# Scores of two heads interleaved, and a second router that reads x directly

**Trace summary.** The page is one execution under the profiler, slowest core; times in us unless marked ns, Lnnn a source line. Parts: engine busy times, 40 slices in busy tenths (PEclk is TensorE's granted clock), DMA queues, the critical chain, the costliest instruction groups (busy, mean ns, idle before and its releaser), DMA issues.

```text
span 672.6 us, 20757 instructions
## 1 busy us (share of the span) xinstructions
PE 650.3 (97%) x7436; PEld 565.4 (84%) x7436; DVE 428.0 (64%) x996; ACT 452.6 (67%) x1149; POOL 300.3 (45%) x220
## 2 busy tenths in 40 slices
PE   8999998999899999999999999999999999999994
PEld 5557676888899999988999898758999999999994
DVE  6699666578797666565644459886975444444442
ACT  3567878454798877777756478727986665566661
POOL 1004436447156545545563313312565555555542
PEclk9689999999999999999999999889999999999998
DMA  8809203180798577998967299755654454544532
GB/s 288 316 18 301 59 28 98 23 310 28 257 270 179 109 176 188 210 255 198 210 129 109 35 355 385 265 196 131 132 80 81 74 81 79 72 84 72 77 54 31
DMA packets 106713, 101.64 MB, mean 151 GB/s; under 512 B 53019, under 2 KB 92069, under 8 KB 105718
## 3 DMA queue, kind: packets, MB, share of 16 engines
q1 hardware_dynamic: 91110, 79.21, 39.8%
q0 software_dynamic: 14976, 20.58, 19.7%
q10 hardware_dynamic: 528, 0.52, 0.2%
HBM read 62.74 MB, written 26.26 MB: 132 GB/s over the span
## 4 chain that ended last, share of the span: by engine, by line
PE 85%; DVE 5%; POOL 4%; ACT 2%; issue 2%; DMA 1%; SPq 1%; POOLq 0%; DVEq 0%; ACTq 0%
PE bank L1334 10%; PE bank L1336 10%; PE bank L1335 10%; PE bank L1347 10%; PE bank L1348 10%; PE bank L1349 10%; PE bank L1457 2%; POOL weights L863 2%; PE bank L1034 2%; PE bank L979 1%; PE bank L1036 1%; PE bank L1035 1%; PE bank L1217 1%; PE bank L1198 1%; PE bank L1115 1%
## 5 line engine op out<-in xcount | busy, mean ns | idle before, releaser
L1710 ACT ACTIVATE work<-bank,b_cols 128x128 f32<-128x128 f32 x624 | 178.5, 385 | 129.4 <-PE bank L1336 129.0
L1334 PE MATMUL bank<-x_arena,weights 128*128 128x128 f16 x1248 | 213.1, 219 | 1.6 <-issue 1.5
L1335 PE MATMUL bank<-x_arena,weights 128*128 128x128 f16 x1248 | 213.1, 219 | 0.0
L1336 PE MATMUL bank<-x_arena,weights 128*128 128x128 f16 x1248 | 213.1, 219 | 0.0
L2206 DVE TENSOR_TENSOR work<-work 128x512 f16<-128x512 f32 x156 | 100.9, 688 | 148.1 <-ACT work L1718 144.3
L1347 PE MATMUL bank<-weights,work 128*128 x624 | 170.2, 273 | 1.4 <-issue 1.1
L1349 PE MATMUL bank<-weights,work 128*128 x624 | 170.1, 273 | 0.0
L1348 PE MATMUL bank<-weights,work 128*128 x624 | 170.1, 273 | 0.0
L1334 PEld LDWEIGHTS bank<-x_arena,weights 128*128 x1248 | 122.1, 98 | 2.8 <-issue 1.8
L1335 PEld LDWEIGHTS bank<-x_arena,weights 128*128 x1248 | 122.1, 98 | 0.8
L1336 PEld LDWEIGHTS bank<-x_arena,weights 128*128 x1248 | 122.1, 98 | 0.0
(11 more groups left out here) (246 smaller groups left out, 1074.7 us busy)
## 6 DMA issues: line engine op xcount, KB each, us to landing
weights<-in_L_ffn_W SPq DMA_DIRECT2D x76, 256.0 KB, 6.4
raw<-in_L_ffn_W SPq DMA_DIRECT2D x44, 256.0 KB, 3.9
split_dram<-row_arena SPq DMA_DIRECT2D x12, 512.0 KB, 5.8
weights<-split_dram SPq DMA_DIRECT2D x3, 2048.0 KB, 16.3
token_rows<-row_arena SPq DMA_DIRECT2D x1, 2072.0 KB, 7.8
weights<-in_L_ffn_sW SPq DMA_DIRECT2D x8, 256.0 KB, 6.9
x_sum<-x_arena SPq DMA_DIRECT2D x4, 512.0 KB, 4.1
x_arena<-in_L_ffn_b SPq DMA_DIRECT2D x2, 1024.0 KB, 6.8
```

The source lines that it names most:

```text
L1334: nc.tensor.matmul(o, w1_at[f][c][0].block(), hi, start=c == 0, stop=False)
L1335: nc.tensor.matmul(o, w1_at[f][c][0].block(), lo, start=False, stop=False)
L1336: m = nc.tensor.matmul(o, w1_at[f][c][1].block(), hi, start=False, stop=c == DC - 1)
L1710: m = nc.scalar.activation(hid[:, k, f * P:f * P + P], h_ps[k][half][:, g * P:g * P + P], ACT.Gelu, bias=b1_cols[n][:, f, bass.ds(e, 1)], ...
```

**Starting point.**

| what | value |
|---|---|
| median of three runs | 672.0 us |
| span of the profiled execution | 672.6 us |
| TensorE busy, share of the span | 97% |
| VectorE, ScalarE, GpSimd busy | 64%, 67%, 45% |
| chain that ended last, share on TensorE | 85% |
| mean granted TensorE clock, 80 to 100 us | 1.00 |
| mean granted TensorE clock, 420 to 440 us and 440 to 460 us | 0.91 and 0.91 |
| first expert matmul of the second feed-forward stage starts at | 456.48 us |

**Computes.**

```python
x = x + tanh(g_xattn[0]) * L0_xattn(layernorm(x), ctx, ctx, ...)   # 16 heads, sigmoid scores
x = x + tanh(g_ffn[0])   * L0_ffn(layernorm(x), ...)               # routed experts and a shared expert
x = x + tanh(g_xattn[1]) * L1_xattn(ctx, layernorm(x), ...)
x = x + tanh(g_ffn[1])   * L1_ffn(layernorm(x), ...)

# L1_ffn, the second router:
logits = x_flat @ Wr                     # x_flat is the normalised x, Wr is 256 x 8
w, ind = top_k(logits, 2)
w = softmax(w)
out = sum over the two experts e of w_e * (gelu(x_flat @ W1[e] + b1[e]) @ W2[e] + b2[e])

# L0_xattn:
scores = sigmoid(einsum('blhd,bshd->bhls', q, k))
o = einsum('bhls,bshd->blhd', scores, v)
```

**Modification.** The scores of heads h and h+1 are issued together, each of the three products for both heads before the next; this holds for all batches (before, from head number 22 on, two heads were issued one after the other without a wait between). The waits and the PSUM banks follow. The second router's columns are centred once (their mean over the 256 inputs is taken off, with a small product on TensorE and one VectorE operation in the first router), its logits come from x as updated by the attention, without norm, and the reciprocal deviation is multiplied onto the difference of the two best logits. The search runs once over 16 tiles. The low halves of batches 1 and 2 move from VectorE to GpSimd, and ScalarE's and TensorE's orders change.

```diff
-            def scores(b, h):
+            def score_pair(b, h):
                 n = HP * b + h
                 if n == HP + 2:
                     pe.wait_ge(x_updated, TB - 1)
-                if n == PAIRED_FROM + 1:
+                if n == PAIRED_FROM:
                     pe.wait_ge(q_ready, B)
-                if n > 2 * HP and not (n >= PAIRED_FROM and n % 2):
+                if HP + 2 <= n < 2 * HP:
+                    pe.wait_ge(prob_done, n - 1)
+                elif n:
                     pe.wait_ge(prob_done, n)
-                elif n > 2 * HP:
-                    pe.wait_ge(prob_done, n - 1)
-                elif n > HP + 2:
-                    pe.wait_ge(prob_done, n - 2)
-                elif n >= 2:
-                    pe.wait_ge(prob_done, n - 1)
-                c, g = h // 4, 32 * (h % 4)
-                m = product_of_pairs(scores_ps(n)[:, :], [k_pair[g:g + 32, l, c, b, :] for l in range(2)],
-                                     [q_pair[b % 2][g:g + 32, l, c, :] for l in range(2)], True, True)
-                m.then_inc(score_done, 1)
+                for i, (lk, lq) in enumerate(((0, 0), (0, 1), (1, 0))):
+                    for j in range(2):
+                        c, g = (h + j) // 4, 32 * ((h + j) % 4)
+                        m = nc.tensor.matmul(scores_ps(n + j)[:, :], k_pair[g:g + 32, lk, c, b, :], q_pair[b % 2][g:g + 32, lq, c, :],
+                                             start=i == 0, stop=i == 2)
+                        if i == 2:
+                            m.then_inc(score_done, 1)
...
+            for c in range(DC):
+                m = nc.tensor.matmul(gate_sums_ps, minus_half[:, 0:1].broadcast_to([P, P]), gate_cols[:, 1, c, :], start=c == 0, stop=c == DC - 1)
+            m.then_inc(gate_sums_done, 1)
...
             def router_turn1(b, h):
...
-                if h == 0 and b:
-                    keep_clock(tp_ps[0], 2)
-                if (b, h) == (B - 1, 1):
-                    pe.wait_ge(last_half, 1)
-                else:
-                    pe.wait_ge(router_ln_done, half_no(b, h))
+                pe.wait_ge(x_updated, TT + TB * b + 2 * h + 2)
                 for c in range(DC):
                     for t in range(2):
-                        m = nc.tensor.transpose(half_ps(h)[:, c, t * P:t * P + P], router_xln[b][:, 2 * h + t, c * P:c * P + P], ident)
+                        m = nc.tensor.transpose(half_ps(h)[:, c, t * P:t * P + P], x_sb[:, TB * b + 2 * h + t, c * P:c * P + P], ident)
...
+            for h in range(2):
+                router_turn1(0, h)
             for b in range(B):
                 for h in range(2):
-                    router_turn1(b, h)
-                for h in range(2):
                     router_logits1(b, h)
+                    if b < B - 1:
+                        router_turn1(b + 1, h)
...
+            keep_clock(bank[7], 10)
+            router_counts(1, 0, TT)
             rows_low(B - 1)
-            router_counts(1, 0, TT - TB)
-            keep_clock(bank[6], 3)
-            router_counts(1, TT - TB, TT)
-            keep_clock(bank[6], 24)
+            keep_clock(bank[6], 20)
             row_table(1)
...
-            for b in range(B):
-                halves(norm_router, b)
-                if b == 0:
-                    halves(attended_squares, 3)
-                    nc.scalar.activation(minus_ident, ident, ACT.Copy, scale=-1.0)
-                if b == 2:
-                    router_high(b)
-                halves(router_read_out, b)
-                if b != 2:
-                    router_high(b)
-            weights_of_experts(1, 0, TT - TB)
+            halves(norm_router, 0)
+            halves(attended_squares, 3)
+            nc.scalar.activation(minus_ident, ident, ACT.Copy, scale=-1.0)
+            halves(router_read_out, 0)
+            router_high(0)
+            halves(router_read_out, 1)
+            norm_router(1, 0)
+            halves(router_read_out, 2)
+            norm_router(1, 1)
+            halves(router_read_out, 3)
+            router_high(1)
+            halves(norm_router, 2)
+            router_high(2)
+            norm_router(3, 0)
+            router_high(3)
             nc.scalar.activation(rows_wide, ...)
             nc.scalar.activation(tiles_wide, ...)
             nc.scalar.activation(token16, cst("token"), ACT.Copy)
-            weights_of_experts(1, TT - TB, TT)
+            weights_of_experts(1, 0, TT)
...
+            def centred_gate():
+                dve.wait_ge(gate_sums_done, 1)
+                V.scalar_tensor_tensor(gate_cols[:, 1, :, :], gate_sums_ps.unsqueeze(1).broadcast_to([P, DC, E]), 1.0 / P, gate_cols[:, 1, :, :], ALU.mult, ALU.add)
...
             last_norm()
-            router_low(1)
-            router_low(2)
-            pick_experts(1, 0, TT - TB)
-            pick_experts(1, TT - TB, TT)
-            row_words_of(1, 0, TT - TB)
-            row_words_of(1, TT - TB, TT)
+            pick_experts(1, 0, TT)
+            row_words_of(1, 0, TT)
             place_rows(1)
```

More of the change, by code:

```diff
@@ L265, in scores_ps @@
                 return s_ps[n % 2]
-            return bank[1] if n >= PAIRED_FROM and n % 2 else s_ps[0]
+            return s_ps[0] if n % 2 == 0 else bank[1 if n == 2 * HP + 1 or n >= PAIRED_FROM else 5]
         def o_ps(b, c):
@@ L280, in build @@
         vsum_ps = bank[7][:, 0:DC * B]
+        gate_sums_ps = bank[1][:, 0:E]
         turned_ps = (bank[0], bank[1], bank[7], bank[3])
@@ L287, in logits1_ps @@
         def logits1_ps(i):
-            return bank[6][:, i * E:TT * E] if i < TT - TB else bank[2][:, (i - TT + TB) * E:TB * E]
+            return bank[6][:, i * E:TT * E]
         counts_ps = [bank[k][:, 0:(TT + 1) * E] for k in (4, 7)]
@@ L382, in build @@
         turn_taken = sem("turn_taken")
+        gate_sums_done = sem("gate_sums_done")
         half_picked, weight_picked = per_layer("half_picked"), per_layer("weight_picked")
@@ L694, in store_rows @@
             def store_rows(n, first, end):
-                sp.wait_ge(words_ready, n + 1 + first // (TT - TB))
+                sp.wait_ge(words_ready, n + 1)
                 sp.wait_ge(rows_lo, (B - 1) * (n + 1))
@@ L819, in _ @@
             store_rows(1, TT - TB, TT)
+            sp.wait_ge(router_tp_done, 2 * B)
             sp.wait_ge(router_ln_done, 2 * B - 1)
@@ L949, in _ @@
                 mid_roots(i, count + 1)
-                if i == norm1(2, B - 2):
-                    pool.wait_ge(shift_ready, B - 1)
-                    router_rows_low(0)
+            for b in range(B - 1):
+                router_rows_low(b)
             first_rows(1)
@@ L1145, in router_counts @@
             def router_counts(n, first, end):
-                pe.wait_ge(picked_ready, n + 1 + first // (TT - TB))
+                pe.wait_ge(picked_ready, n + 1)
                 counts = counts_ps[n]
@@ L1208, in shared_down @@
                 if first == 0 and i == 1:
-                    pe.wait_ge(prob_done, SHARED_FROM)
+                    pe.wait_ge(prob_done, PAIRED_FROM)
                 if first == 0 and i >= 2:
@@ L1235, in _ @@
             pe.wait_ge(q_ready, 1)
-            scores(0, 0)
-            scores(0, 1)
+            score_pair(0, 0)
             transposed(1)
-            scores(0, 2)
-            scores(0, 3)
+            score_pair(0, 2)
             value_sums()
-            scores(0, 4)
-            scores(0, 5)
+            score_pair(0, 4)
             head_values(0, values_made)
-            scores(0, 6)
-            scores(0, 7)
+            score_pair(0, 6)
             values(0, 0)
@@ L1251, in _ @@
             pe.wait_ge(q_ready, 2)
-            scores(1, 0)
-            scores(1, 1)
+            score_pair(1, 0)
             transposed(2)
-            for h in range(2, HP):
-                scores(1, h)
+            for h in range(2, HP, 2):
+                score_pair(1, h)
             head_values(2, pe_setup)
@@ L1265, in _ @@
                     n = HP * b + h
[L1266 to L1270, removed]
+                    if n % 2 == 0:
+                        score_pair(b, h)
                     if (b, h) == (3, 0):
                         values(2, 1)
-                    if (b, h) == (2, 1):
+                    if (b, h) == (2, 2):
+                        pe.wait_ge(prob_done, 2 * HP + 2)
                         transposed(3)
@@ L1469, in router_turn1 @@
                     pe.wait_ge(router_xlnT_ready, half_no(b - 1, h))
-                if h == 0 and b:
-                    keep_clock(tp_ps[0], 2)
-                if (b, h) == (B - 1, 1):
-                    pe.wait_ge(last_half, 1)
-                else:
-                    pe.wait_ge(router_ln_done, half_no(b, h))
+                pe.wait_ge(x_updated, TT + TB * b + 2 * h + 2)
                 for c in range(DC):
                     for t in range(2):
-                        m = nc.tensor.transpose(half_ps(h)[:, c, t * P:t * P + P], router_xln[b][:, 2 * h + t, c * P:c * P + P], ident)
```

(27 more changed lines are left out.)

**Forecast.** The prediction took the routing chain to bound the start of the feed-forward stage's TensorE work. From 672.0 us it took 3.5 us for the second router and 1.0 us for the attention: 667.5 us, range 664.8 to 670.3.

**Effect.** The kernel now needs 0.75% more time.

The changed kernel is slower: 676.24 us (median of 9 runs) against 670.58 us for the kernel before (9 runs), ratio 1.0075, 95% interval 1.0045 to 1.0105. Timed a second time, again beside the kernel before, it took 674.13 us (12 runs) against 669.93 us (23 runs), ratio 1.0042, interval 1.0015 to 1.0068. Ratios and intervals are taken over the fast runs of each kernel alone, so a ratio need not be the quotient of the two medians. The profiled execution took 676.24 us, its span is 673.7 us.

A forecast was written before the change was run, and what follows sets the result against it.

The forecast's parts named there:

- Time taken off the routing chain reaches the end: Both changed places: the feed-forward stage behind is TensorE work starting once routing lets it, so routing time saved reaches the end.
- The search runs from about 430.5 to 435.2: Second router: logits ready before 430.5 without the norm, subtractions on GpSimd, one 128x128 search of 4.6 us ending near 435.2.
- ScalarE's idle gap of 2.94 us closes: Second router: earlier turns close the gap before ScalarE's wide copy; tanh ends near 436.5, placing starts near 437.4, 4.5 us earlier.
- 3.5 us gained in the router: Second router: placing 4.5 us earlier, less 1 us taken off for TensorE, leaves 3.5 us.
- 1 us off for TensorE's idle, lower clock and the remainders behind the counting: Second router: 1 us deducted because TensorE idles before counting, may clock down, and the last rows' remainders come after counting.
- counter case: No gain: idle halves TensorE's clock, late fillers delay the row table, paired scores' waits cost 1 us; 672.5 us; slower 0.04.
- The paired scores gain 1 us: First attention: six heads of the third batch become three pairs, up to 2.4 us of TensorE, counted as 1 us.

**Why the prediction was wrong.**

The forecast was 667.5 us, 4.5 us faster; measured were 5.7 and 4.2 us slower, by the medians of two timings. **The main cause of the slowdown is TensorE's clock in the second router.** The change cut the filler matmuls of `keep_clock` there (by the source from 52 to 38) and left TensorE idle for 4.3 and 6.0 us before the counting in two profiles. TensorE then ran at 1.2 GHz for the counting and the last rows' remainders, which stand ahead of the row table in its order together with 20 fillers, and again for the first microseconds of the expert stage. With 8 fillers put back between the logits and 26 instead of 10 ahead of the counting the kernel took 670.47 us at a median clock of 0.988, beside 674.13 us at 0.982 for the changed kernel and 669.93 us at 0.990 for the kernel before.

Times given below as "after the update" count from the start of the last batch's attention update on VectorE, so that profiles can be compared. Point by point:

- *Time taken off the routing chain reaches the end, since the expert stage is TensorE work.* Held, and it worked against the change: the first expert matmul came 33.8 us after the update instead of 31.9. From there to the end it took 1.3 us more than before, since that stage began at a clock of 0.60 (217.4 us against 216.1).
- *The search runs from about 430.5 to 435.2, since it needs no norm and the subtractions go to GpSimd.* Failed. Moving two subtractions off VectorE saved 2.35 us of its work, but GpSimd's three, 2.06 us each, then held three VectorE operations of the last norm and the search for 5.4 us. The forecast treated work on another engine as free. The search ended at 437.7. With the subtractions moved behind the search it ended 11.3 us after the update instead of 15.2, and the hold came back on the operations behind it.
- *ScalarE's idle gap of 2.94 us closes, so placing starts 4.5 us earlier.* Failed. The gap came back as waits of 0.90 us for turned halves, because the turns, read-outs and logits go back and forth between two engines. Part of it had been the lower clock in the one profile that was read: with the old router at a clock of 1.00 it was 2.07 us. ScalarE's wide copy began 0.7 us earlier after the update, and the placing 0.8 us (16.6 against 17.4).
- *3.5 us gained in the router.* This sum failed even without the clock. With the fillers put back, at a clock of 1.00, the first expert matmul came 30.7 us after the update; with the old router at a clock of 1.00 (the paired scores alone) also 30.7. One profile of each was taken.
- *1 us off for TensorE's idle, lower clock and the remainders behind the counting.* The right mechanism with the wrong size; this is the term that decided the sign. Putting the fillers back was worth 3.0 us in the mean of 12 runs each, and the first expert matmul moved from 34.2 to 30.7 us after the update. Counting and remainders took 5.5 us at the lower clock (437.74 to 443.20) and 2.9 us with the fillers put back, and the row table stands behind them: it began at 447.52, straight behind the 20 fillers. That the row table is held back stood in the forecast's counter case, not in its sum.
- *The paired scores gain 1 us.* The trace gives 2.15 us up to the last attention update (422.45 against 424.60), with pairs at 0.82 us in place of single heads at 0.81, but over seven profiles of kernels with these pairs that start varied from 418.97 to 423.65. The times do not resolve it: with the pairs alone the ratio to the kernel before was 1.0003, interval 0.9969 to 1.0037.
- *The counter case*, idle before counting, late fillers and a late row table, was the right story for the router, but for the fillers: the 20 took 4.48 and 4.83 us in two profiles, where they took 4.48 us at a clock of 1.00, and were late because what stood ahead of them was slow. It was priced to end at 672.5 us, no gain, and being slower was given 4 chances in 100; it had no price for the expert stage starting at the lower clock.

What remains open is the size of the hold by itself. Its 5.4 us are read from the trace; it also lengthened the idle that lowered the clock. With the three subtractions moved behind the search, and no filler put back, the kernel took 671.49 us (ratio to the kernel before 0.9991, interval 0.9953 to 1.0028): TensorE idled 2.10 us and counted at full clock. So either change brought the time back, and in the time the hold and the clock are not fully apart. Nor is it shown which of the two groups of fillers did the work.

**What to carry to other kernels.**

Before fillers are thinned out or work is moved ahead of TensorE's next wait, add up how long TensorE will then stand idle, and price what stands in its order just behind that wait at half clock; fillers of a fixed number on the path to a needed product become a delay of their own. Work moved from VectorE to GpSimd is not off VectorE's chain while the two run side by side on SBUF tensors: look at what VectorE does in those microseconds. When runs of one kernel spread by 2%, read the granted clock of every run before comparing two medians.

**What the runs showed of the hardware.**

A VectorE operation on 4 columns, 0.15 us alone, took 2.02 us beside a GpSimd subtraction of 128x1024 elements, and ended with it. When the subtractions were moved behind the search, it took 0.16 us again, and other operations were held. In the profile with the fillers put back, a copy out of PSUM and a reduction took their usual 0.29 us beside the same subtraction.

TensorE was busy for 10.00 of 10.00 us by the profile and still at a clock of 0.50, in an execution where its work was transposes, 8-column float32 logits and one 512-column filler per step. Busy time in the profile does not tell which clock the engine has. The Trainium skill's page TensorE: Matmul & The Clock Gate, Part 1 (The HAM clock gate), describes two levels, with the lower one as the default that activity lifts. The trace agrees on the two levels: ten fillers of 512 columns took 2.32 us at a clock of 1.00 in one profile of the changed kernel, and 4.43 us at 0.50 in the profile with 6 fillers ahead of the row table. Which level is the default no run here shows.
